# Low keys ahead of a merge, a chunk's last merge in the next chunk, four places for copied units

### What is the reference?

```python
def _L0_xattn_ref(x, context, Wq, bq, Wk, bk, Wv, bv, Wo, bo):   # x (2,512,512), context (2,8192,384)
    q = x @ Wq.T + bq
    k = context @ Wk.T + bk
    v = context @ Wv.T + bv
    # 16 heads of 32
    attn = jnp.einsum('bihd,bjhd->bhij', q, k) * SCALE
    attn = jax.nn.softmax(attn, axis=-1)
    out = jnp.einsum('bhij,bjhd->bihd', attn, v)
    return out.reshape(B, NQ, IN_DIM) @ Wo.T + bo
...
x = x + _L0_xattn_ref(_layernorm(x), ctx_768, ...)
x = x + _L0_attn_ref(_layernorm(x), ...)      # self attention with a tanh gate
x = x + _L0_ffn_ref(_layernorm(x), ...)       # quantised feed-forward
```

### Which lines change?

In steps 7 and 15 of a chunk the low keys now stand ahead of that step's merge. The last merge of a chunk, and the small merge of its direct maxima, move into the next chunk (`close`), behind that chunk's first two reductions. The pairs of copied units get four places in place of two, numbered on across the chunks, and ScalarE and GpSimd wait for counts of merges that fit this.

```diff
@@ -261,7 +261,9 @@
         kh = m.sb("kh", [P, 2, G, CH], F32R)
         kl = m.sb("kl", [P, 2, G, CH], F32R)
         vs = m.sb("vs", [P, 2, G, TPC, P])
-        copied = m.sb("copied", [P, 2, 2, 2 * CH], BF16)
+
+        NCOPIED = 4
+        copied = m.sb("copied", [P, NCOPIED, 2, 2 * CH], BF16)
         top = m.sb("top", [P, MERGES, 2, 2 * CH], BF16)
         direct = m.sb("direct", [P, 2, ND, 2])
         top_direct = m.sb("top_direct", [P, ND, 2])
@@ -286,7 +288,7 @@
         NPROD = 2 * G * KC * len(PASSES)
         UNIT = KC * len(PASSES)
 
-        COPY_CREDIT, REDUCE_CREDIT, MERGE_CREDIT, V_CREDIT, KL_CREDIT = 4, 4, 2, 2, 1
+        COPY_CREDIT, REDUCE_CREDIT, MERGE_CREDIT, V_CREDIT, KL_CREDIT = 4, 4, NCOPIED, 2, 1
 
         def by_act(n):
 
@@ -346,7 +348,7 @@
 
                         pool.wait_ge(v_done, (i * 2 + (s + 1)) * TPC)
                         pool.wait_ge(context.loaded[s], (i + 2) * 16)
-                        pool.wait_ge(merged, (i * 2 + s) * MERGES + MERGE_CREDIT)
+                        pool.wait_ge(merged, (i * 2 + s) * MERGES - 1 + MERGE_CREDIT)
                         for k in range(KC):
                             context.high_piece(pool, s, k, one[:, :])
                         for k in range(KC):
@@ -379,8 +381,8 @@
                     a = by_act(n)
                     act.wait_ge(s_done, c * NS + (n + 1))
                     if a % 2 == 0:
-                        act.wait_ge(merged, c * MERGES + (a // 2 - 1 + MERGE_CREDIT))
-                    act.activation(copied[:, a // 2 % 2, a % 2, :], s_ps[SLOTS[s * NS + n]][:, :, :].rearrange("p e k -> p (e k)"),
+                        act.wait_ge(merged, c * MERGES + (a // 2 + 1 - NCOPIED + MERGE_CREDIT))
+                    act.activation(copied[:, (s * MERGES + a // 2) % NCOPIED, a % 2, :], s_ps[SLOTS[s * NS + n]][:, :, :].rearrange("p e k -> p (e k)"),
                                    ACT.Copy).then_inc(s_copied, 1)
 
                 act.wait_ge(bk_loaded, 16)
@@ -479,9 +481,9 @@
                     dve.wait_ge(s_done, c * NS + (n + 1))
                     dve.tensor_reduce(direct[:, s, d, :], s_ps[SLOTS[s * NS + n]][:, :, :], AX.X, ALU.max).then_inc(s_reduced, 1)
 
-                def merge(c, k, fresh):
+                def merge(c, s, k, fresh):
                     dve.wait_ge(s_copied, c * NA + (2 * k + 2 + COPY_CREDIT))
-                    unit, to = copied[:, k % 2, :, :], top[:, k, :, :]
+                    unit, to = copied[:, (s * MERGES + k) % NCOPIED, :, :], top[:, k, :, :]
                     if fresh:
                         dve.tensor_copy(to, unit).then_inc(merged, 1)
                     else:
@@ -524,6 +526,10 @@
                 for u in range(G):
                     low_keys(0, 0, u)
                 for b in range(B):
+                    def close(c, s, fresh):
+                        merge(c, s, MERGES - 1, fresh)
+                        merge_direct(c, s, fresh)
+
                     def chunk(i, s, left, cb):
                         c = i * 2 + s
                         ready = 0
@@ -531,21 +537,18 @@
                             for n in (2 * y, 2 * y + 1):
                                 if not BY_ACT[n]:
                                     reduce_scores(c, s, n)
-                            while 2 * ready + 2 <= by_act(2 * y):
-                                merge(c, ready, cb == 0)
-                                ready += 1
+                            if y == 1 and cb != 0:
+                                close(c - 1, 1 - s, cb == 1)
                             if y % 4 == 3 and exists(left, 1):
                                 low_keys(i + s, 1 - s, y // 4)
-                            if y % 8 == 3:
-
-                                merge(c, ready, cb == 0)
+
+                            while 2 * ready + 2 <= by_act(2 * y + 2 if y % 8 == 3 else 2 * y):
+                                merge(c, s, ready, cb == 0)
                                 ready += 1
-                        merge_direct(c, s, cb == 0)
-                        while ready < MERGES:
-                            merge(c, ready, cb == 0)
-                            ready += 1
+                        assert ready == MERGES - 1
 
                     every_chunk(dve, b, chunk, 2, 2)
+                    close((b + 1) * NCH - 1, 1, False)
                     fold(b)
                 dve.wait_ge(row_done, 1)
                 dve.tensor_scalar(shift[:, :], s_ps[0][:, 0, 0:P], -1.0, None, ALU.mult).then_inc(negated, 1)
```

### What did one profiled run look like?

The page is one execution under the profiler, slowest core; times in us unless marked ns, Lnnn a source line. Parts: engine busy times, 40 slices in busy tenths (PEclk is TensorE's granted clock), DMA queues, the critical chain, the costliest instruction groups (busy, mean ns, idle before and its releaser), DMA issues. The chain is left out here.

```text
span 2636.4 us, 37545 instructions
## 1 busy us (share of the span) xinstructions
PE 2379.9 (90%) x12102; PEld 1168.1 (44%) x12105; DVE 2240.7 (85%) x1747; ACT 2026.6 (77%) x2255; POOL 302.1 (11%) x296
## 2 busy tenths in 40 slices
PE   6999999979999985999999999999999985939695
PEld 3655555545555542333333333333333323833272
DVE  3799999999999997999999999999999985170486
ACT  3788888868888884999989898988888861448276
POOL 1122222231221204000000000000000001001000
PEclk9999999989999986999999999999999997969898
DMA  4343343333433425898888887878787751057000
GB/s 183 120 157 129 132 151 136 132 111 129 167 119 131 153 99 127 211 211 192 183 198 193 199 192 192 196 188 181 186 180 183 170 127 48 1 172 167 1 1 32
DMA packets 219653, 381.01 MB, mean 145 GB/s; under 512 B 22688, under 2 KB 121248, under 8 KB 210336
## 3 DMA queue, kind: packets, MB, share of 16 engines
q1 hardware_dynamic: 207024, 304.48, 39.1%
q0 software_dynamic: 9216, 67.11, 13.8%
q10 hardware_dynamic: 3328, 8.39, 0.9%
HBM read 197.32 MB, written 115.47 MB: 119 GB/s over the span
## 5 line engine op out<-in xcount | busy, mean ns | idle before, releaser
L819 ACT ACTIVATE a_pr<-a_sps 128x1024 f32<-128x1024 f32 x1024 | 989.0, 1023 | 147.1 <-PE a_sps L726 101.3
L866 DVE TENSOR_TENSOR a_total<-a_pr,a_total 128x2048 f32<-128x2048 f32 x440 | 1014.1, 2305 | 56.4 <-ACT a_pr L819 5.3
L383 ACT ACTIVATE c_copied<-c_sps 128x1024 bf16<-128x1024 f32 x640 | 634.8, 1024 | 161.7 <-PE c_sps L442 147.9
L726 PE MATMUL a_sps<-a_qs,a_ks 98*128 98x512 f32 x2048 | 615.7, 422 | 35.0 <-ACT a_pr L819 21.2
L726 PEld LDWEIGHTS a_sps<-a_qs,a_ks 98*128 98x128 f32 x2048 | 346.0, 188 | 513.5 <-ACT a_pr L819 449.8
L739 PE MATMUL a_ops<-a_pr,a_v 128*32 128x512 f32 x4096 | 546.3, 605 | 0.9 <-DMA a_v<-values 0.8
L480 DVE TENSOR_REDUCE c_direct<-c_sps 128x2 f32<-128x1024 f32 x384 | 460.2, 1219 | 22.8 <-PE c_sps L442 22.3
L489 DVE TENSOR_TENSOR c_top<-c_copied,c_top 128x2048 bf16<-128x2048 bf16 x300 | 364.8, 1217 | 0.7 <-ACT c_copied L383 0.7
L416 PE MATMUL c_pps<-context_parts,context_wk 128*128 128x512 f32 x1152 | 335.5, 418 | 20.2 <-DVE c_kl L474 14.0
L422 PE MATMUL c_pps<-context_wv,context_parts 128*128 128x512 f32 x1152 | 336.3, 419 | 0.0
L442 PE MATMUL c_sps<-c_kh,context_qh 32*128 32x512 f32 x2048 | 292.4, 503 | 28.3 <-DVE c_direct L480 24.9
(11 more groups left out here) (197 smaller groups left out, 1353.0 us busy)
## 6 DMA issues: line engine op xcount, KB each, us to landing
a_ks<-keys_high SPq DMA_DIRECT2D x512, 128.0 KB, 3.7
a_last_total<-a_pr POOLq DMA_DIRECT2D x64, 1024.0 KB, 8.1
keys_high<-c_kh SPq DMA_DIRECT2D x32, 1024.0 KB, 4.4
keys_low<-c_kl SPq DMA_DIRECT2D x32, 1024.0 KB, 6.7
values<-c_vs SPq DMA_DIRECT2D x32, 1024.0 KB, 8.0
a_ks<-keys_low SPq DMA_DIRECT2D x256, 128.0 KB, 3.8
a_v<-values SPq DMA_DIRECT2D x128, 256.0 KB, 6.1
context_cx<-in_context SPq DMA_DIRECT2D x32, 768.0 KB, 4.2
```

The costliest lines, as they stand in the source:

```text
L383: act.activation(copied[:, a // 2 % 2, a % 2, :], s_ps[SLOTS[s * NS + n]][:, :, :].rearrange("p e k -> p (e k)"), ACT.Copy).then_inc(s_cop ...
L726: last = pe.matmul(s_ps[SLOTS[u]][:, e, :], ks[:, s, j, t * P:(t + 1) * P], qs[:, r, j, :], start=True, stop=True)
L819: act.activation(pr[:, place(u), :, :], s_ps[SLOTS[u]][:, :, :], ACT.Exp).then_inc(exp_done, 1)
L866: dve.tensor_tensor(to, unit, to, ALU.add).then_inc(summed, 2)
```

### How long did it take before?

| | |
|---|---|
| time, median of 3 | 2634.85 us (2634.07 to 2637.72) |
| the profiled execution | 2638.16 us, span 2636.4 us |
| TensorE matmul busy over the span | 2379.9 us, 90% |
| VectorE busy | 2240.7 us, 85% |
| ScalarE busy | 2026.6 us, 77% |
| GpSimd busy | 302.1 us, 11% |
| VectorE reductions of scores, 384 | 460.2 us, 1219 ns each |
| VectorE merges, 300 | 364.8 us, 1217 ns each |
| VectorE low keys, 128 | 95.4 us, 745 ns each |
| ScalarE copies of scores, 640 | 634.8 us, 1024 ns each |

### Did it help?

About level: a run takes 0.22% more time than it did.

The changed kernel took 2642.89 us (median of 20 runs, 2639.37 to 2647.06), the kernel before, run beside it, 2636.67 us (20 runs). The ratio is 1.0022, with a 95% interval of 1.0015 to 1.0029: slower by some 6 us. The profiled execution took 2644.28 us with a span of 2642.5 us, 6.1 us longer than that of before.

The account below looks back on a forecast made before the run. Pass 1 was taken as bound by VectorE and TensorE briefly holding each other up, with at most 17 us to gain. Sixteen pairs at 0.1 to 0.2 us more gave some 2 us, thus 2637 us, range 2624 to 2650.

Parts of the forecast that it names:

- the case that had 0.42: Whole kernel: time within 0.2% of the kernel before, given a chance of 0.42.
- slower by more: Whole kernel: slower than the kernel before by more than 0.2%, given a chance of 0.35.
- The ceiling: Pass 1: no work is added or removed, so the gain is at most VectorE's 17.1 us of waiting for scores.
- The chunk's end: Odd chunk's end: about 4.05 us of VectorE work for a 5.25 us stretch; wait becomes about 1.2 us a pair.
- The sum without the overlap: Pass 1: 16 pairs of chunks, each 0.1 to 0.2 us longer, some 2 us more in all.
- The earlier low keys: Steps 7 and 15: low keys come one merge (1.22 us) earlier, ending most of TensorE's 13.7 us of waiting.
- the longer loop at the odd chunk's end: Last unit takes the place a reduction frees; TensorE has the second step's scores 5.25 us after that reduction began.
- the way to clearly slower: GpSimd's second low piece overlaps the fifth merge by 0.4 us; if that delays each chunk, 12 us more, 2649 us.
- Four places: Places of the pairs of copied units: they save ScalarE waits that lie off the loop setting the time.

### Why was the prediction right in its direction and too small in its size?

Forecast were 2637 us, within 0.2% the likeliest, in a range of 2624 to 2650; measured were 2642.89 us, against 2636.67 for the kernel before beside it, 0.22% slower (0.15 to 0.29%). So the case that had 0.42 did not clearly come; the measured time lies at its edge, and slower by more had 0.35.

The main cause of the outcome is that one merge in a chunk runs beside a piece of GpSimd's work (a subtraction that makes the low part of the context) and takes 1.47 us in place of 1.21, in a loop that the moved last merge has left without slack for it. With GpSimd's pieces set behind other merges, and nothing else changed, the changed kernel took 2636.52 us against 2639.65 for the kernel before on that chip (ratio 0.9990), and two chunks took 56.70 us in place of 57.17. The long merges are little or no loss by themselves: with the low keys early but the chunk's end as before, the merges were as long, and the kernel took 2633.75 us (ratio 0.9984), faster than before; the pieces set elsewhere there brought nothing that the time shows (2633.65 us). The lengths of pass 1, one trace each, say the same: 935.1 us before, 939.9 in the changed kernel and 934.3 with the pieces elsewhere, thus 5.6 us for the long merges; with the chunk's end as before 933.6 and 932.2, thus 1.4 us.

**What can be gained.** The ceiling was put at VectorE's 17.1 us of waiting for scores. The best kernel measured, with the low keys early, the pieces moved and the chunk's end as before, was 6 us faster than the kernel before (2633.65 against 2639.65): a third of that ceiling. With the low keys early alone it was the same 6 us (2633.75).

**The chunk's end.** The forecast was that TensorE has the second step's scores 5.25 us after the reduction that frees its place, that VectorE has only about 4.05 us of work for that stretch, and that its wait there becomes 1.2 us. Measured: 5.24 us (from 301.77 to the end of the scores' matmuls, 306.38 plus 0.63), with waits of 0.63 and 0.43 us, 1.06 in all; over the loop 18.0 us in place of 17.1. It held too that the waiting there takes the place of nearly all the rest of VectorE's waits in the loop. The sum without the overlap came close: 0.1 to 0.2 us more a pair of chunks were forecast, 56.70 against 56.73 us measured.

**The earlier low keys.** It was said that they end most of TensorE's 13.7 us of waiting for them. In the changed kernel 12.8 us are left: the stalls left the places behind steps 7 and 15 and came up behind steps 3 and 11 (0.22 us at 312.48, 0.24 at 326.52), where VectorE now runs later. The second thing said was that a stall of TensorE costs time only where VectorE then waits for it, so that the longer loop at the odd chunk's end sets the time. That gave the right balance but not what each part is worth. Moved alone, with the chunk's end as before, the low keys ended the matmuls' waits for them and took the kernel to 2633.75 us (ratio 0.9984). And with the last merge moved but the low keys late, the kernel took 2652.57 us (ratio 1.0050), VectorE's waits rising to 32.9 us. So the moved merge with its four places costs 0.5% by itself; the earlier low keys win 0.6% beside it where no merge is lengthened (1.0050 to 0.9990) and only 0.28% where one is (1.0050 to 1.0022). The balance of nearly nothing without the overlap was forecast rightly, by a sum over the loop that holds both; the two sizes inside it were not seen.

**The step that failed** is the overlap's place in the forecast. It was worked out (0.4 us of overlap in each chunk, 12 us in all) but stood, with an "if", as the way to clearly slower, not as a term of the sum. It happened in 28 of the 32 chunks: 28 merges of 1.46 to 1.48 us. The records do overlap by 0.38 us, as said, but the merge lengthens by 0.26, so by some 7 us in all and not 12. With that the forecast of some 2 us slower would have read 9; measured were 6.

**Four places.** ScalarE's waits for merges had been put off the loop. They fell from 4.2 us to 1.0 us, in the same change that lost 6 us; the four places were run neither alone nor apart from the moved merge, so what they bring or cost by themselves stays open.

### What carries over to other kernels?

When an operation moves on one engine, look at who starts on the semaphore just ahead of it: here the low keys that stood behind a merge were also the quiet time of a GpSimd piece, and moving them gave back about half of what the move had won (0.28% in place of 0.6%). Where two engines hold each other up in turn, follow the loop once round with both parts of a change in it, and see whether a wait that goes at one place comes back at another, as 12.8 of TensorE's 13.7 us did here. And test a suspected cause with each other part of the change in and out: the same long merges cost 0.3% beside the moved merge and nothing that the time shows without it. Before a risk that can be worked out is set aside, ask whether the change makes it certain to occur; if it does, it belongs in the sum.

### What did the runs show of the hardware?

A bf16 merge of two inputs in SBUF on VectorE, begun 0.38 us before the end of a subtraction on GpSimd that also reads two inputs there (320.94 against 321.32), took 0.26 us longer, 1.47 in place of 1.21, while the piece on GpSimd kept its 1.28 us. Beside the reductions from PSUM the same pieces ran with no cost to be seen on either side: 1.28 us, and 2.35 us for two reductions. Once in the changed kernel's trace a merge began first, the second of the two in the first line here; it kept its length, and the GpSimd operation that began beside it took 1.68 us, where 29 others of its kind took 1.04. The small merge of the direct maxima then began 1.02 us before that operation's end and took 1.06 us in its turn, in place of 0.17.

```profile
532.12 2.34 DVE L491 TENSOR_TENSOR c_top<-c_copied,c_top 128x2048 bf16<-128x2048 bf16 x2
...
533.73 1.68 POOL L120 TENSOR_TENSOR context_parts<-context_cx,c_one 128x512 fp32r<-128x512 f32 x1 [10.47 <-PE c_pps L424]
...
534.39 1.06 DVE L499 TENSOR_TENSOR c_top_direct<-c_top_direct,c_direct 128x24 f32<-128x24 f32 x1
```

The Trainium skill's page "SBUF — State Buffer" (section "SBUF: two separate sides") says that VectorE and GpSimd share a pair of ports by an exclusive lock, taken also by a VectorE operation with two inputs in SBUF against a GpSimd operation that reads there, and that whoever starts first keeps it for the whole instruction. The trace agrees as to who loses, whichever of the two started second; the lengthening of 0.26 us is less than the 0.38 us for which the records overlap, and that of 0.89 us less than 1.02, which that page alone would not have given.
